# Edge weights of a graph layer in two fp32r parts instead of three bf16 parts

## The chip, the core and the metric

The kernel runs on one core of a Trainium2 chip. The metric is the device time of one execution in microseconds (us). The kernel before took 1157.63 us, the median of 3 runs (1155.49 to 1160.7).

The engines are named as in the profile: PE is TensorE's matrix product, PEld its weight load, DVE VectorE, ACT ScalarE, POOL GpSimd, SP SyncE.

## The reference

The reference is a chain of four residual layers over x, 1250 nodes by 1024 values. The change touches the first one, a graph layer. With xn the layer norm of x:

```python
h = sigmoid(xn @ wenc.T + benc)                      # 1250 x 500
h2 = h @ conv_weight
msgs = h2[src] * edge_weight[:, None]                # 20000 edges
agg = segment_sum(msgs, dst, num_segments=1250)
hout = agg + h @ lin_weight.T
x = x + hout @ wdec.T + bdec
```

The edges are sorted by dst. Then follow an int8 product with `rhs`, a second graph layer (four steps over the same edges, each edge counted once and weighed by a tanh of node values) and a gated feed-forward layer.

## The kernel before, in words

**The edges as two matrices.** Instead of gathering rows for 20000 edges, the kernel builds two dense matrices over (source, target): `edges[:, 0:10, :]` holds the sum of the edge weights between two nodes, `edges[:, 10:20, :]` (also called `counts`) holds how many edges there are. A source node is split in s = src // 125 and src % 125. The 20000 edges are cut in CH = 160 chunks of 125, one edge on each partition. Since dst is sorted, the targets of a chunk lie in a window of W = 22 columns. For one chunk:

- DVE makes two one-hots (`hots`, lines 680 and 682): a plain one, 125 x 125, from `src_lo`, and the window's, 125 x 220 (10 values of s by 22 targets), from `key`. Both compare a row of numbers `iota` (bf16) with one value for each partition.
- The weight of an edge is cut in three bf16 parts (lines 658 to 665). ACT multiplies the plain one-hot with parts 0 and 1 (`weigh`, line 1151, two instructions), POOL with part 2 (line 516).
- PE multiplies each of the three weighed one-hots with the window's one-hot into one half of a PSUM bank (line 1462), and the plain one-hot with it into the other half (line 1464): `chunk_product`, four products of 220 columns.
- DVE adds the bank, 440 columns, onto the window of both matrices (`add_chunk`, line 697). These adds must follow one another.

There are SLOTS = 4 slots of one-hots and four banks. PE starts chunk c when the add of chunk c - 4 is done (`chunk_added`), and when its one-hots are (`part01_ready`, `part2_ready`, `hot_ready`). On DVE the order is fixed: one-hots of chunk c, then the add of chunk c - 3. Every eighth chunk DVE also loads the start columns of eight windows into registers (line 689).

**Work beside the chunks.** PE's order is written out by hand: behind each chunk's four products comes one product of the dense layers (`dense_product`, f32). In the trace an f32 product is two MATMUL instructions. The dense products are the encoder's (line 1478, 416 or 418 columns; 24 of them are issued ahead of the chunks, between transposes of the layer norm, and 72 beside chunks 0 to 71), those of `conv` (line 1490, 500 columns, 40) and those of `lin` (line 1497, 500 columns, 32, then 250 columns, 16). ACT takes the results out of PSUM between its `weigh` instructions (lines 1160, 1163, 1167).

**Before the chunks.** DVE normalises tiles 0 to 3 of x (line 621), then prepares the edges (from line 648 to line 719; each small instruction waits for the one before it through the semaphore `prep`), makes the one-hots of chunks 0 to 3, and normalises tiles 4 to 9. PE transposes each tile (line 1451), ACT copies the transposes out (line 1144), takes square roots for the norms (line 1129) and fills the matrices with zeros (line 1135) in its remaining time.

**After the chunks** `edges_done` (line 758) releases PE's products of h2 with the edge matrix (line 1544, f32), and from there the rest of the program follows. Later stages use pairs of fp32r values, a high part rounded by ACT and a low part subtracted on POOL or DVE: line 1575 (decoder), line 1679 (second graph layer, products of 512 columns), line 1730 (feed-forward layer, 314 and 312 columns).

## Time and profile before

| | |
|---|---|
| median of 3 runs | 1157.63 us (1155.49 to 1160.7) |
| the profiled execution's own time | 1153.28 us |
| its span in the trace | 1151.5 us |
| TensorE clock granted, mean over the span | 0.999 |
| PE busy | 1114.1 us (97%) |
| DVE, ACT, POOL busy | 737.2 (64%), 538.8 (47%), 428.0 (37%) |
| first plain product of chunk 0 to the flag behind the last chunk | 46.0 to 228.7 us |

The profile is of one execution. Its own time is 1.8 us more than its span. A MATMUL record overlaps the next one, since matmuls are pipelined and their ends are modelled: what a product takes of PE's time is the distance from its start to the start of the next one, not the duration in its row. Some matmul records can be missing.

### The profile page before, as it was taken

What the parts mean: (1) busy time and instruction counts of PE and PEld (TensorE: products, weight loads), DVE (VectorE), ACT (ScalarE), POOL (GpSimd) and SP (SyncE); (2) the same over time, 40 slices, a digit from 0 to 9 for tenths busy, and PEclk for the clock granted to TensorE, in tenths of its full rate; (3) what the DMA queues carried; (4) which work ended last, traced back from release to release, by engine and by line L of the source; (5) the groups of instructions that cost most, each with busy time, mean ns of one, the idle gap of its engine ahead of it and who ended that gap; (6) DMA issues with size and microseconds to landing.
All of it is one profiled execution on the core that took longest, in us unless ns stands there. A gap on an engine that the chain in (4) does not pass through costs nothing.

```text
span 1151.5 us, 17002 instructions
## 1 busy us (share of the span) xinstructions
PE 1114.1 (97%) x5812; PEld 872.7 (76%) x5812; DVE 737.2 (64%) x1469; ACT 538.8 (47%) x1038; POOL 428.0 (37%) x394
## 2 busy tenths in 40 slices
PE   5999999999998999999999999999999999999997
PEld 3666555655576655578778777778999998999997
DVE  6888877867679877765884867757432347432222
ACT  8766666713058501344544645637533334533310
POOL 2133333392167011254444453662433323333331
PEclk9999999999999999999999999999999999999999
DMA  9100101062043200010000000000122221222234
GB/s 240 54 1 1 36 1 38 25 175 54 4 143 126 101 1 1 19 55 1 1 19 1 1 1 1 14 24 19 55 78 84 65 67 55 79 84 76 73 99 154
DMA packets 20576, 61.13 MB, mean 53 GB/s; under 512 B 2638, under 2 KB 6287, under 8 KB 20503
## 3 DMA queue, kind: packets, MB, share of 16 engines
q1 hardware_dynamic: 20503, 60.18, 17.6%
q8 instruction: 42, 0.69, 0.2%
q14 instruction: 31, 0.25, 0.1%
HBM read 55.06 MB, written 5.12 MB: 52 GB/s over the span
## 4 chain that ended last, share of the span: by engine, by line
PE 71%; issue 15%; DVE 8%; POOL 3%; ACT 3%; DMA 0%; DVEq 0%; SPq 0%; POOLq 0%; ACTq 0%
PE ps L1679 21%; PE ps L1730 14%; PE ps L1544 7%; PE ps L1598 6%; PE ps L1478 5%; PE ps L1462 4%; PE ps L1490 3%; PE ps L1497 3%; PE ps L1589 3%; POOL w_lo L563 3%; PE ps L1575 1%; DVE arena_high L621 1%; PE ps L1464 1%; PE ps L1451 1%; DVE st L603 1%
## 5 line engine op out<-in xcount | busy, mean ns | idle before, releaser
L1730 PE MATMUL ps<-x_hi,w_hi 128*128 128x314 f32 (+1 forms) x736 | 227.8, 310 | 2.7 <-POOL w_lo L563 2.5
L1730 PE MATMUL ps<-x_hi,w_lo 128*128 128x314 f32 (+1 forms) x736 | 226.0, 307 | 0.0
L1730 PE MATMUL ps<-x_lo,w_hi 128*128 128x314 f32 (+1 forms) x736 | 225.7, 307 | 0.0
L563 POOL TENSOR_TENSOR w_lo<-w_raw,w_hi 128x1024 fp32r<-128x1024 f32 x48 | 114.8, 2392 | 237.1 <-ACT w_hi L1295 235.0
L558 POOL TENSOR_TENSOR m_lo<-m_scratch,m_hi 125x500 fp32r<-125x500 f32 (+1 forms) x120 | 137.4, 1155 | 145.3 <-ACT m_hi L1304 145.1
L1679 PE MATMUL ps<-g_hi,m_hi 125*125 125x512 f32 x400 | 160.2, 401 | 2.2 <-DVE state L942 2.2
L1679 PE MATMUL ps<-g_lo,m_hi 125*125 125x512 f32 x400 | 158.3, 396 | 0.0
L1679 PE MATMUL ps<-g_hi,m_lo 125*125 125x512 f32 x400 | 157.9, 395 | 0.0
L1730 PEld LDWEIGHTS ps<-x_hi,w_hi 128*128 128x128 f32 x736 | 139.0, 189 | 3.3 <-issue 2.7
L1730 PEld LDWEIGHTS ps<-x_lo,w_hi 128*128 128x128 f32 x736 | 139.2, 189 | 0.0
L1730 PEld LDWEIGHTS ps<-x_hi,w_lo 128*128 128x128 f32 x736 | 139.0, 189 | 0.0
L1151 ACT ACTIVATE arena_high<-arena_high 125x125 bf16<-125x125 bf16 x320 | 109.7, 394 | 44.1 <-DVE arena_high L680 40.9
L1304 ACT ACTIVATE m_hi<-m_scratch 125x500 fp32r<-125x500 f32 (+1 forms) x120 | 66.3, 552 | 122.6 <-PE ps L1679 70.4
L697 DVE TENSOR_TENSOR arena_low<-ps,arena_low 125x440 f32 x160 | 98.6, 616 | 31.6 <-PE ps L1464 23.6
L516 POOL TENSOR_TENSOR arena_high<-arena_high 125x125 bf16<-125x125 bf16 x160 | 63.5, 398 | 135.5 <-DVE arena_high L680 135.5
L924 DVE TENSOR_TENSOR m_scratch<-ps,arena_low 125x500 f32<-125x500 f32 (+1 forms) x120 | 69.5, 584 | 68.1 <-ACT ps L1329 66.2
L1462 PEld LDWEIGHTS ps<-arena_high 125*125 125x125 bf16 x480 | 58.9, 137 | 65.5 <-issue 63.3
L1679 PEld LDWEIGHTS ps<-g_hi,m_hi 125*125 125x125 f32 x400 | 74.3, 186 | 22.9 <-issue 2.6
L1679 PEld LDWEIGHTS ps<-g_hi,m_lo 125*125 125x125 f32 x400 | 74.3, 186 | 19.0
L1679 PEld LDWEIGHTS ps<-g_lo,m_hi 125*125 125x125 f32 x400 | 74.5, 186 | 17.8 <-issue 0.2
L1544 PE MATMUL ps<-arena_low 125*125 125x500 f32 (+1 forms) x240 | 84.5, 513 | 2.0 <-DVE flag L758 2.0
L1478 PE MATMUL ps<-arena_low,arena_high 128*125 128x416 f32 (+1 forms) x192 | 82.1, 528 | 1.2 <-ACT arena_low L1144 1.2
(185 smaller groups left out, 1935.1 us busy)
## 6 DMA issues: line engine op xcount, KB each, us to landing
w_raw<-in_W_ffn SPq DMA_DIRECT2D x48, 512.0 KB, 3.5
arena_high<-in_x SPq DMA_DIRECT2D x10, 448.0 KB
arena_high<-in_rhs SPq DMA_DIRECT2D x8, 512.0 KB, 3.6
arena_low<-in_rhs SPq DMA_DIRECT2D x8, 512.0 KB, 4.0
arena_low<-in_x SPq DMA_DIRECT2D x7, 448.0 KB
out_x<-arena_low SPq DMA_DIRECT2D x1, 2240.0 KB
arena_low<-in_W SPq DMA_DIRECT2D x1, 2048.0 KB, 9.0
arena_high<-in_wenc_t SPq DMA_DIRECT2D x4, 500.0 KB, 10.1
```

The source lines that it names most:

```text
L558: pool.tensor_tensor(m_lo[0:TN, p % RING, m], m_scratch[0:TN, p % RING, m], m_hi[0:TN, p % RING, m].bitcast(F32), ALU.subtract).then_inc(l ...
L563: pool.tensor_tensor(w_lo[b][:], w_raw[raw][:], w_hi[b][:].bitcast(F32), ALU.subtract).then_inc(w_lo_set, 1)
L697: dve.tensor_tensor(window, bank(4 + b, 2 * NT * W).rearrange("p (a w) -> p a w", w=W), window, ALU.add).then_inc(chunk_added, 1)
L924: dve.tensor_tensor(m_scratch[0:TN, p % RING, 0:cnt * TN], tanh_slot(p, cnt * TN), counts16[:, s, t0 * TN:(t0 + cnt) * TN], ALU.mult).then ...
L1151: last = act.activation(lo_hot[b][:, p, 0:TN], lo_hot[b][:, 3, 0:TN], ACT.Copy, scale=w_part[:, p, bass.ds(c, 1)])
L1304: act.activation(m_hi[0:TN, p % RING, m], m_scratch[0:TN, p % RING, m], ACT.Copy).then_inc(hi_set, 1)
L1462: pe.matmul(bank(4 + b, NT * W), lo_hot[b][:, p, 0:TN], win_hot[b], start=(p == 0), stop=(p == 2), skip_group_check=True)
L1478: last = pe.matmul(bank(n % 4, cn), wenc[:, k, m * TN:(m + 1) * TN], xlnT[:, k, c0:c0 + cn], start=(k == 0), stop=(k == KD - 1))
L1544: last = pe.matmul(bank(a % 4, cn), h2[:, s, m * TN:(m + 1) * TN], edges[:, s, c0:c0 + cn], start=(s == 0), stop=(s == NT - 1))
L1598: last = pe.matmul(bank(input_bank(t)), xT[t % 2][:, k, :], w1[:, k, :], start=(k == 0), stop=(k == KD - 1))
L1679: last = pe.matmul(bank(t % ACCS), lhs[0:TN, slot, m], rhs_s[0:TN, s, :], start=(s == 0 and i == 0), stop=(s == NT - 1 and i == 2))
L1730: last = pe.matmul(bank(2 * b + g, cn, 128), lhs[w_at][:, w], rhs_s[operand][:, k, c0:c0 + cn], start=(k == 0 and j == 0), stop=(k == KD - ...
```

## The change

The edge weight is cut in two parts in place of three: a high part rounded to fp32r by ACT (`w_high`, one instruction of 125 x 160), and the rest, subtracted on DVE (`w_rest`). Eight instructions of DVE's preparation go, and one subtraction and a wait for ACT (`w_high_set`) come. The plain one-hot and the window's are written as fp32r, 4 bytes a value, by the same two DVE instructions from the same bf16 `iota`. ACT weighs the plain one-hot once, POOL once. PE makes three products of 220 columns for a chunk, all of fp32r. The slots are wider and lie elsewhere in the same arena. Nothing behind the chunks is changed.

```diff
--- before.py
+++ after.py
@@ -222,18 +222,18 @@
         e_int = columns(0, 2).bitcast(I32).rearrange("p (a c) -> p a c", a=2)
         e_f = columns(2, 2).rearrange("p (a c) -> p a c", a=2)
         e_w = columns(4)
-        w_part = columns(5, 3).rearrange("p (a c) -> p a c", a=3)
-        src_lo, s0, s1, s2, key0, key = (columns(8 + i) for i in range(6))
-        base_i = columns(14).bitcast(I32)
+        w_rest = columns(6)
+        s0, s1, s2, key, src_lo, key0 = (columns(i) for i in (7, 8, 9, 10, 0, 1))
+        base_i = columns(2).bitcast(I32)
+        w_high = own("w_high", o_f + 5 * CH, [128, CH])
         extremes = at(o_d, 2 * CH).rearrange("p (a c) -> p a c", a=2)
         reduced = at(o_d + 2 * CH, 2 * CH).rearrange("p (a c) -> p a c", a=2)
-        as_bf16 = at(o_d + 4 * CH, CH // 2).bitcast(BF16)
-        hot_words = 252 + NT * W // 2
-        o_hot = [o_e + 3 * D, o_e + 3 * D + hot_words, o_f + 15 * CH, o_f + 15 * CH + hot_words]
-        assert len(o_hot) == SLOTS and 2 * hot_words <= D and o_hot[3] + hot_words <= ARENA
-
-        lo_hot = [at(o, 252).bitcast(BF16).rearrange("p (a s) -> p a s", a=4) for o in o_hot]
-        win_hot = [at(o + 252, NT * W // 2).bitcast(BF16) for o in o_hot]
+        o_hot = [o_e + 3 * D, o_e + 3 * D + 384, o_f + 11 * CH, o_f + 11 * CH + 384]
+        o_win = [o_e + 3 * D + 768] + [o_f + 11 * CH + 768 + b * 224 for b in range(3)]
+        assert len(o_hot) == SLOTS and o_win[0] + NT * W <= o_f and o_win[3] + NT * W <= ARENA
+
+        lo_hot = [own(f"lo_hot{b}", o, [128, 3, 126]) for b, o in enumerate(o_hot)]
+        win_hot = [own(f"win_hot{b}", o, [128, NT * W]) for b, o in enumerate(o_win)]
 
 
 
@@ -352,8 +352,9 @@
         ld_wg = [sem("ld_wg0"), sem("ld_wg1")]
         ld_block = [sem("ld_block0"), sem("ld_block1")]
         consts = sem("consts")
-        matrices_zero, plain_ready, part01_ready, part2_ready, deg_rows = (
-            sem("matrices_zero"), sem("plain_ready"), sem("part01_ready"), sem("part2_ready"), sem("deg_rows"))
+        matrices_zero, plain_ready, high_ready, rest_ready, deg_rows = (
+            sem("matrices_zero"), sem("plain_ready"), sem("high_ready"), sem("rest_ready"), sem("deg_rows"))
+        w_high_set = sem("w_high_set")
 
         ln_var, ln_std, ln_step, ln_out = sem("ln_var"), sem("ln_std"), sem("ln_step"), sem("ln_out")
         turned, turned_out = sem("turned"), sem("turned_out")
@@ -513,9 +514,9 @@
                 with pool.Fori(0, CH - SLOTS + 1, SLOTS) as c:
                     for b in range(SLOTS):
                         pool.wait_ge(plain_ready, j * CH + c + b + 1)
-                        pool.tensor_tensor(lo_hot[b][:, 2, 0:TN], lo_hot[b][:, 3, 0:TN],
-                                           w_part[:, 2, bass.ds(c + b, 1)].to_broadcast([TN, TN]),
-                                           ALU.mult).then_inc(part2_ready, 1)
+                        pool.tensor_tensor(lo_hot[b][0:TN, 1, 0:TN], lo_hot[b][0:TN, 2, 0:TN].bitcast(F32),
+                                           w_rest[:, bass.ds(c + b, 1)].to_broadcast([TN, TN]),
+                                           ALU.mult).then_inc(rest_ready, 1)
 
             pool.wait_ge(edges_done, 1)
             pool.tensor_tensor(deg_sum_rows, counts[:, 0, 0:N], counts[:, 1, 0:N], ALU.add).then_inc(deg_rows, 1)
@@ -654,14 +655,8 @@
             then(dve.tensor_scalar(s2, s1, -MAGIC, None, ALU.add))
             then(dve.scalar_tensor_tensor(src_lo, s2, -float(TN), e_f[:, 0, :], ALU.mult, ALU.add))
             then(dve.tensor_scalar(key0, s2, float(W), 1.0, ALU.mult, ALU.add))
-            rest = e_w
-            for p in range(3):
-                then(dve.tensor_copy(as_bf16, rest))
-                then(dve.tensor_copy(w_part[:, p, :], as_bf16))
-                if p < 2:
-                    left = [s0, s1][p]
-                    then(dve.tensor_tensor(left, rest, w_part[:, p, :], ALU.subtract))
-                    rest = left
+            dve.wait_ge(w_high_set, 1)
+            then(dve.tensor_tensor(w_rest, e_w, w_high[0:TN, :].bitcast(F32), ALU.subtract))
 
             dve.wait_ge(prep_max, 1)
             then(dve.tensor_tensor(s0, reduced[:, 0, :], reduced[:, 1, :], ALU.add))
@@ -677,9 +672,9 @@
 
             def hots(c, b):
 
-                dve.tensor_scalar(lo_hot[b][:, 3, 0:TN], iota[0:TN, 0:TN], src_lo[:, bass.ds(c, 1)], None,
+                dve.tensor_scalar(lo_hot[b][0:TN, 2, 0:TN], iota[0:TN, 0:TN], src_lo[:, bass.ds(c, 1)], None,
                                   ALU.is_equal).then_inc(plain_ready, 1)
-                dve.tensor_scalar(win_hot[b], iota[0:TN, :], key[:, bass.ds(c, 1)], None,
+                dve.tensor_scalar(win_hot[b][0:TN, :], iota[0:TN, :], key[:, bass.ds(c, 1)], None,
                                   ALU.is_equal).then_inc(hot_ready, 1)
 
             start_regs = [dve.alloc_register(f"start{b}") for b in range(STARTS)]
@@ -1147,10 +1142,8 @@
 
             def weigh(c, b, i):
                 act.wait_ge(plain_ready, i + 1)
-                for p in range(2):
-                    last = act.activation(lo_hot[b][:, p, 0:TN], lo_hot[b][:, 3, 0:TN], ACT.Copy,
-                                          scale=w_part[:, p, bass.ds(c, 1)])
-                last.then_inc(part01_ready, 1)
+                act.activation(lo_hot[b][0:TN, 0, 0:TN], lo_hot[b][0:TN, 2, 0:TN].bitcast(F32), ACT.Copy,
+                               scale=w_high[0:TN, bass.ds(c, 1)].bitcast(F32)).then_inc(high_ready, 1)
 
             def group_out(n):
                 act.wait_ge(mm, n + 1)
@@ -1175,6 +1168,9 @@
                     zero(*ROOT_ZEROS[2])
                 for half in range(2):
                     turned_copy(t, half, (4 if t >= EARLY else 0) + 2 * (t % 2) + half)
+                if t + 1 == EARLY:
+                    act.wait_ge(ld_edges, 3 * LANDED)
+                    act.activation(w_high[0:TN, :], e_w, ACT.Copy).then_inc(w_high_set, 1)
                 zero(*ZEROS_AT.get(t, (0, 0)))
                 for c in WEIGH_AT.get(t, ()):
                     weigh(c, c, c)
@@ -1455,13 +1451,13 @@
             pe.wait_ge(consts, 8)
 
             def chunk_product(b, i):
-                pe.wait_ge(part01_ready, i + 1)
-                pe.wait_ge(part2_ready, i + 1)
+                pe.wait_ge(high_ready, i + 1)
+                pe.wait_ge(rest_ready, i + 1)
                 pe.wait_ge(hot_ready, i + 1)
-                for p in range(3):
-                    pe.matmul(bank(4 + b, NT * W), lo_hot[b][:, p, 0:TN], win_hot[b],
-                              start=(p == 0), stop=(p == 2), skip_group_check=True)
-                pe.matmul(bank(4 + b, NT * W, TN, NT * W), lo_hot[b][:, 3, 0:TN], win_hot[b],
+                for p in range(2):
+                    pe.matmul(bank(4 + b, NT * W), lo_hot[b][0:TN, p, 0:TN], win_hot[b][0:TN, :],
+                              start=(p == 0), stop=(p == 1), skip_group_check=True)
+                pe.matmul(bank(4 + b, NT * W, TN, NT * W), lo_hot[b][0:TN, 2, 0:TN], win_hot[b][0:TN, :],
                           start=False, stop=True, skip_group_check=True).then_inc(chunk_sum, 1)
 
             def dense_product(i):
```

## Rows read from the trace of the kernel before

**Rows 1.** The page: busy time, share of the span and instructions of each engine.

```profile
PE 1114.1 (97%) x5812; PEld 872.7 (76%) x5812; DVE 737.2 (64%) x1469; ACT 538.8 (47%) x1038; POOL 428.0 (37%) x394
```

**Rows 2.** Windows of three stretches: engine, busy us, (x instructions); granted clock; DMA share, GB/s.

```profile
46.00:125.00 79.00, 78.94 (x435) 51.70 (x433) 69.23 (x216) 57.38 (x161) 28.27 (x72) 1.00 0.05 14
125.00:214.00 89.00, 88.65 (x433) 51.70 (x434) 69.40 (x216) 58.09 (x163) 28.57 (x73) 1.00 0.08 24
214.00:229.00 15.00, 12.97 (x95) 11.13 (x94) 13.21 (x43) 11.44 (x33) 5.35 (x14) 1.00 0.08 16
```

**Rows 3.** Critical chain in time, two kinds of chunk: start, us, piece.

```profile
46.27 0.72 PE ps L1478 x2
...
121.66 0.71 PE ps L1478 x2
...
126.80 0.85 PE ps L1490 x2
...
212.90 0.85 PE ps L1497 x2
```

**Rows 4.** The same chain: three weighed edge products of one chunk.

```profile
126.42 0.28 PE ps L1462 x3
```

**Rows 5.** Waits, 46 to 214 us: total, times, longest.

```profile
DVE arena_low L697 <- PE ps L1464: 23.4, 80, 1.7
```

**Rows 6.** Timeline of PE, fp32r products of 314 columns.

```profile
899.91 0.31 PE L1730 MATMUL ps<-x_hi,w_lo 128*128 128x314 f32 x1
...
902.51 0.31 PE L1730 MATMUL ps<-x_hi,w_lo 128*128 128x314 f32 x1
```

**Rows 7.** Timeline of PE, fp32r products of 512 columns.

```profile
520.70 0.40 PE L1679 MATMUL ps<-g_hi,m_hi 125*125 125x512 f32 x1
...
521.88 0.39 PE L1679 MATMUL ps<-g_hi,m_lo 125*125 125x512 f32 x1
```

**Rows 8.** Timeline of PE weight loads, eight in a row of 4-byte values.

```profile
32.95 0.84 PEld L1451 LDWEIGHTS ps<-ident,arena_high 125*128 125x128 f32 x8 [0.54 <-DVE arena_high L621]
```

**Rows 9.** Timeline of DVE, one period where DVE waits for nothing.

```profile
217.42 0.25 DVE L680 TENSOR_SCALAR arena_high<-iota,arena_high 125x125 bf16<-125x125 bf16 x1
217.58 0.27 DVE L682 TENSOR_SCALAR arena_high<-iota,arena_high 125x220 bf16<-125x220 bf16 x1
217.76 0.61 DVE L697 TENSOR_TENSOR arena_low<-ps,arena_low 125x440 f32 x1
218.29 0.25 DVE L680 TENSOR_SCALAR arena_high<-iota,arena_high 125x125 bf16<-125x125 bf16 x1
```

**Rows 10.** Groups by form, DVE, 126 to 214 us.

```profile
L682 DVE TENSOR_SCALAR arena_high<-iota,arena_high 125x220 bf16<-125x220 bf16 x72 | 19.5, 271 | 0.0
L680 DVE TENSOR_SCALAR arena_high<-iota,arena_high 125x125 bf16<-125x125 bf16 x71 | 17.8, 250 | 0.0
```

**Rows 11.** One line, a tensor_scalar from f32 to f32: min/median/max ns.

```profile
L916 DVE TENSOR_SCALAR arena_high<-ident,dot_a x40: 269/278/1296, 449.5 to 739.7; 125x125 f32<-125x125 f32 x40
```

**Rows 12.** Groups by form, POOL, 126 to 214 us.

```profile
L516 POOL TENSOR_TENSOR arena_high<-arena_high 125x125 bf16<-125x125 bf16 x72 | 28.6, 398 | 60.4 <-DVE arena_high L680 60.4
```

**Rows 13.** Groups by form, POOL, 400 to 900 us.

```profile
L558 POOL TENSOR_TENSOR m_lo<-m_scratch,m_hi 125x250 fp32r<-125x250 f32 x40 | 29.4, 737 | 47.1 <-ACT m_hi L1304 47.1
```

**Rows 14.** Timeline before the chunks, all engines.

```profile
19.36 0.24 DVE L659 CAST arena_high<-arena_high 125x160 bf16<-125x160 f32 x1
...
19.85 5.89 ACT L1135 ACTIVATE arena_low<-ones 125x1275 f32<-125x1275 f32 x5
...
21.75 0.33 DVE L667 TENSOR_TENSOR arena_high<-arena_high 125x160 f32<-125x160 f32 x1
```

**Rows 15.** Timeline of POOL, first one-hot products.

```profile
27.70 0.76 POOL L516 TENSOR_TENSOR arena_high<-arena_high 125x125 bf16<-125x125 bf16 x2 [1.31 <-DVE arena_high L680]
```

**Rows 16.** Timeline of DVE, a one-hot beside them.

```profile
27.77 0.41 DVE L682 TENSOR_SCALAR arena_high<-iota,arena_high 125x220 bf16<-125x220 bf16 x1
```

**Rows 17.** Timeline of PE, transposes of the sixth tile.

```profile
35.26 1.07 PE L1451 MATMUL ps<-ident,arena_high 125*128 125x125 f32 x8 [1.24 <-DVE arena_high L621]
```

## The prediction

> **What bounds the kernel now.** I read the page first. PE is busy 97% of the span [rows 1], so time can come back only where PE itself works less, or where PE waits for the engine that the change relieves. The windows by stage say more: beside the chunks PE is busy 78.94 of 79.00 us and then 88.65 of 89.00 us, at the full granted clock, DVE about 69 of either [rows 2]. The last 15 us are another case: PE is busy 12.97, DVE 13.21.
>
> The chain in order of time gives the period of a chunk. The encoder's pieces start at 46.27 and at 121.66 us with 69 chunks between them, 1.093 us each; those of conv and lin at 126.80 and 212.90 us with 70 between them, 1.230 us each [rows 3]. Every piece of the chain here is PE's own. Inside a chunk, the four edge products run from 126.42 to 126.80 us: 0.38 us, 0.095 each, and the rest, 0.85, is the f32 dense product [rows 3, 4]. So the four products are work on the path, in full. DVE waits for PE before its add, 23.4 us in 80 waits that are long enough to be listed [rows 5]: it follows, it does not lead. Where nothing holds DVE it has a period of its own, 217.42 to 218.29, 0.87 us [rows 9]; that is under 1.093, but over what PE needs for the last 16 chunks, whose dense products are half as wide. There DVE leads.
>
> **PE's products (the main term).** Three products of 4-byte values take the place of four of bf16. No row shows fp32r at 220 columns. Two things bound such a product. One is its stream: from start to start 18 products of 314 columns take 2.60 us, 0.144 each [rows 6], and 5 of 512 take 1.18 us, 0.236 each [rows 7]; the line through both gives 0.101 at 220. The other is its weight load: eight loads of 4-byte values in a row take 0.84 us, 0.105 each [rows 8]. The larger counts: 0.105, and the chunk's three products take 0.315 in place of 0.38, 0.065 less. Ends: not dearer than bf16, 0.095 each, which saves 0.095 for a chunk; or no cheaper than at 314 columns, 0.144, which makes 0.43 and costs 0.05. I take 0.105, since the loads are rows of just this kind and the line is close under it. The break-even is 0.38 / 3 = 0.127 a product. For the 144 chunks that PE leads: 144 x 0.065 = 9.4 us less (ends 13.7 less, 7.6 more).
>
> A rule speaks against the 4-byte one-hots. The rows show a product of bf16 every 0.095 us with its 125-column load hidden [rows 4], and 4-byte loads at 0.105 [rows 8], so the wider type loses something on the load, but little. The Trainium skill, page "TensorE: Matmul & The Clock Gate", sections "LDWEIGHTS (loading the stationary operand)" and "Weight-path perf modes", has a load take its columns over 1.2 GHz and grants the fast load to no fp32 operand, and only to 128 weights: 125 / 1.2 = 104 ns for either type. By that (an estimate from the page) three products take 0.312, 0.068 less, 9.8 us in the sum; the trace agrees for 4-byte loads and disagrees for bf16, which the page would also hold to 104.
>
> **DVE's one-hots.** They now write 4 bytes. L680 takes 250 ns for 125 columns, L682 271 for 220 [rows 10]. The nearest row is L916, the same instruction from f32 to f32, 125 columns, median 278 [rows 11]: 28 ns more at 125, thus in proportion 49 at 220, 0.077 for a chunk. DVE's own period goes from 0.87 to 0.95, still under PE's new 1.03 (encoder) and 1.165: hidden, with 0.08 to spare in the encoder's part. The register load at every eighth chunk comes on top; four banks let DVE be late by it. Lower end: nothing. Upper end: a one-hot that runs as slowly as the add does. A line through L680 and L682 leaves 0.22 us at no columns [rows 10], and the add takes 0.61 for 440 [rows 9], which makes 0.9 ns a column: 0.33 and 0.42, +0.23 for a chunk. In the last 16 chunks, where DVE leads, some 12 periods with one-hots lengthen: 12 x 0.077 = 0.9, with a bit of contention 1.0 us more (ends 0 and 2.8).
>
> From 125 to 220 columns the bf16 one-hot grows by 21 ns, 0.22 ns a column [rows 10]. The Trainium skill, page "VectorE: DVE Perf Modes", section "What auto-detection actually checks", has the fastest mode only where input and output are both 16-bit, and half its pace for one SBUF input of another type. By it a column costs 0.22 ns more: 345 columns, an estimate of 0.076 for a chunk. L916 against L680 agrees (28 ns for 125 columns).
>
> **ACT and POOL.** ACT weighs once in place of twice; it is not on the chain, so I put the relief at nothing. POOL's product takes 398 ns [rows 12] and becomes one of 4-byte values: such a one takes 737 at 250 columns [rows 13], so between 0.4 and 0.5 at 125. POOL is idle 60.4 us of 88 in this stretch [rows 12], which hides it; without that cover it would add 0.1 a chunk. What could bite is that the two disturb each other: L682 took 0.41 in place of 0.27 when POOL was at work [rows 15, 16]. In steady state POOL starts when L682 ends and is done before DVE's next one-hot if the period is 0.95 or more; it is tight only in the last 16 chunks.
>
> **The preparation.** Between 19.36 and 21.75 us DVE runs the eight instructions that go, 2.39 us [rows 14]. In their place it waits for ACT's `w_high`. ACT is free for it at 19.85, where it now goes on with zeros [rows 14]; with some 0.3 for 160 columns and 0.4 for the subtraction and its wait, L667 starts at about 20.6, 1.15 earlier. Queued behind DVE's new wait are the window keys, four pairs of one-hots (4 x 0.077 = 0.3 more) and the norms of tiles 4 to 9; behind ACT's new instruction the zeros, 0.3 later, which have until the first add. PE waited 1.24 us for the norm of the sixth tile [rows 17], so it gains the net 0.8 (ends 0 and 1.2); the tiles behind it are chained to it through ACT.
>
> **Sum:** -9.4 - 0.8 + 1.0 = -9.2 us. The profiled execution's own time was 1153.3, span 1151.5: it would be 1144.1. The median of the runs shown is 1157.6, 4.3 above it; I forecast that: 1148.4, say 1148. After the flag all waits are relative, so the gain stays.
>
> **The rivals.**
> - *fp32r at 220 columns takes the f32 rate.* The slower side. No product of fp32r under 312 columns is in this trace; the narrower 4-byte products are all f32 and cost 0.85 at 500 columns [rows 3], 0.374 at 220. Then a chunk takes 3 x 0.374 - 0.38 = 0.74 more, 144 times, 107 us, and the last 16 chunks 16 x 0.68 = 11 us more: 1157.6 + 118 - 1 = 1275. It decides from 0.127 a product on. Against it: cost falls nearly in proportion from 512 to 314 columns [rows 6, 7]. For it: 314 is far from 220, and nothing says where this ends. Chance 0.14.
> - *It stays at the price of 314 columns*, 0.144: +7.6 - 0.8 + 1.0, 1165. Chance 0.08. Between it and mine, 0.115 to 0.13 a product, the result is within 0.5%: 0.08.
> - *DVE becomes the bound.* With +0.23 its period is 1.10: 72 chunks at +0.007, 72 at -0.065, 12 periods at +0.23, and 0.9 of the preparation's 1.15 eaten: +0.5 - 4.7 + 2.8 - 0.2 = -1.6, 1156. Against: L916 is fast. For: it writes f32, not fp32r, and reads no bf16. Chance 0.10.
> - *It doesn't do what it says*: a product of fp32r issued as two instructions would show as six MATMULs a chunk; this is the first rival by another way.
>
> **How the numbers follow.** Mine has 0.60. Faster by over 0.5% (5.8 us, about what a measurement of this kernel can tell from no change): mine and a little of the bf16 price, 0.62. Within: 0.08 and DVE's rival, less a bit, 0.17. Slower: 0.14 and most of 0.08, 0.21. The lower end is 0.095 a product: -13.7 - 1.2 + 0.9 = -14, with the scatter of the median 1142. The upper end goes past DVE's rival and most of the 314-column price, to 1163; out of it lies the f32 rate.
>
> **What the profile after would show.** Chunk periods of 1.03 and 1.165 us in the chain; three MATMULs of 220 columns about 0.105 us apart; L680 near 0.28 and L682 near 0.32; DVE still waiting for PE before its add, a little less; a period of 0.95 before the flag; the flag at about 219.5 us. Wrong would be: starts more than 0.127 apart, a DVE that no longer waits in the encoder's part, or a flag that comes earlier while the end doesn't.

## The result and the profile after

| | before | changed |
|---|---|---|
| median | 1156.00 us (5 runs, 1155.49 to 1160.7) | 1146.75 us (5 runs, 1146.1 to 1148.13) |
| the profiled execution's own time, span | 1153.28, 1151.5 us | 1146.10, 1144.3 us |
| TensorE clock granted, mean over the span | 0.999 | 0.996 |
| first plain product of chunk 0 to that of chunk 159 | 180.06 us | 171.60 us |
| first plain product to the flag | 46.0 to 228.7 us | 44.56 to 218.95 us |

The ratio is 0.9923 [0.9907, 0.9938]: 0.8% faster, 9.25 us between the medians. A later series of six runs beside seventeen of the kernel before gave 0.9922 [0.9907, 0.9938], with 8.25 us between its medians.

The page of the changed kernel, busy time by engine:

```profile
PE 1107.3 (97%) x5652; PEld 871.3 (76%) x5652; DVE 743.7 (65%) x1462; ACT 493.5 (43%) x879; POOL 427.2 (37%) x394
```

PE's busy time fell by 6.8 us [rows 1] and DVE's rose by 6.5 (737.2 before); PE still fills 97%. Windows of three stretches (engine, busy us, (x instructions); granted clock; DMA share, GB/s): encoder, conv and lin, the last chunks to the flag.

```profile
44.50:121.00 76.50, 76.03 (x369) 51.84 (x369) 74.34 (x220) 37.73 (x90) 28.46 (x73) 1.00 0.07 18
121.00:205.00 84.00, 84.00 (x366) 51.23 (x365) 75.95 (x217) 37.39 (x90) 28.02 (x72) 1.00 0.07 21
205.00:219.00 14.00, 11.82 (x68) 8.48 (x66) 12.73 (x38) 6.76 (x17) 4.33 (x12) 1.00 0.07 13
```

In conv and lin PE is busy for all 84.00 us, and in the encoder's part for 76.03 of 76.50. DVE is busy 74.34 of 76.50 us in the encoder's part, 97% for some 88% before, and 75.95 of 84.00 us in conv and lin, 90% for some 78% [rows 2]. In the last 14 us it leads, as before. The chain in order of time (start, us, piece), the encoder's and conv's and lin's periods:

```profile
44.83 0.71 PE ps L1474 x2
...
46.89 0.71 PE ps L1474 x2
...
126.57 0.85 PE ps L1486 x2
...
201.18 0.85 PE ps L1493 x2
```

Two periods from 44.83 to 46.89 are 1.03 us each; 64 from 126.57 to 201.18 are 1.166 each. In [rows 3] they were 1.093 and 1.230. The same chain, pieces of the chunk whose dense pair starts at 126.57:

```profile
127.42 0.21 PE ps L1458 x2
127.63 0.11 PE ps L1460
127.74 0.84 PE ps L1486 x2
```

The three edge products take 127.74 - 127.42 = 0.32 us and the dense pair 0.85 (0.84 in the next chunk), where four bf16 products took 0.38 [rows 4] and the dense pair 0.85 [rows 3].

Groups by form, from 46 to 205 us (busy us, mean ns of one | idle before, releaser):

```profile
L692 DVE TENSOR_TENSOR arena_low<-ps,arena_low 125x440 f32 x145 | 89.4, 616 | 9.7 <-PE ps L1460 0.7 <-issue 0.2
L1145 ACT ACTIVATE lo_hot<-lo_hot,w_high 125x125 fp32r<-125x125 f32 x146 | 58.1, 399 | 69.3 <-DVE lo_hot L675 69.3
L517 POOL TENSOR_TENSOR lo_hot<-lo_hot,arena_high 125x125 fp32r<-125x125 f32 x145 | 56.5, 390 | 120.1 <-DVE lo_hot L675 120.1
...
L677 DVE TENSOR_SCALAR win_hot<-iota,arena_high 125x220 fp32r<-125x220 bf16 x145 | 47.4, 327 | 0.0
...
L675 DVE TENSOR_SCALAR lo_hot<-iota,arena_high 125x125 fp32r<-125x125 bf16 x144 | 40.0, 277 | 0.0
```

The one-hots take 277 and 327 ns, where [rows 10] had 250 and 271. POOL's product of 4-byte values takes 390, not more than the 398 of [rows 12]. ACT weighs once for a chunk, 399 ns. The waits of the same stretch (total, times, longest):

```profile
DVE arena_low L692 <- PE ps L1460: 0.7, 1, 0.7
```

Of 23.4 us in 80 listed waits [rows 5] one is left. The 9.7 us of idle time before the adds are not spread evenly. The group of the add in the encoder's part (46 to 121 us), then in that of conv and lin (126 to 203 us):

```profile
L692 DVE TENSOR_TENSOR arena_low<-ps,arena_low 125x440 f32 x73 | 44.9, 616 | 1.6 <-PE ps L1460 0.7 <-issue 0.2
L692 DVE TENSOR_TENSOR arena_low<-ps,arena_low 125x440 f32 x67 | 41.4, 617 | 7.6
```

Beside conv and lin DVE is idle 7.6 / 67 = 0.11 us before each add, beside the encoder next to nothing. The timeline of DVE where nothing holds it:

```profile
207.07 0.28 DVE L675 TENSOR_SCALAR lo_hot<-iota,arena_high 125x125 fp32r<-125x125 bf16 x1
207.26 0.33 DVE L677 TENSOR_SCALAR win_hot<-iota,arena_high 125x220 fp32r<-125x220 bf16 x1
207.50 0.61 DVE L692 TENSOR_TENSOR arena_low<-ps,arena_low 125x440 f32 x1
208.03 0.28 DVE L675 TENSOR_SCALAR lo_hot<-iota,arena_high 125x125 fp32r<-125x125 bf16 x1
```

From 207.07 to 208.03 its period is 0.96 us (0.87 in [rows 9]), and 1.03 - 0.96 = 0.07 is what it has over in the encoder's part. This does not show as idle time, because rows of DVE overlap: here the add starts 0.24 us after L677 (207.26 to 207.50) although L677's row is 0.33 long. In the encoder's part the add starts 0.31 us after it (101.23 to 101.54 in the same view). So DVE still follows PE there, with little to spare.

The preparation, timeline of ACT and DVE:

```profile
19.46 0.35 ACT L1173 ACTIVATE w_high<-arena_high 125x160 fp32r<-125x160 f32 x1
...
19.91 0.32 DVE L659 TENSOR_TENSOR arena_high<-arena_high,w_high 125x160 f32<-125x160 f32 x1 [0.97 <-ACT w_high L1173]
...
20.27 0.32 DVE L662 TENSOR_TENSOR arena_high<-arena_high 125x160 f32<-125x160 f32 x1
```

DVE's eight instructions of 2.39 us [rows 14] are gone; in their place stands a wait of 0.97 us for `w_high` and one subtraction.

The first tiles of the chunks' part, timeline of PE, with the first plain product:

```profile
34.15 1.07 PE L1447 MATMUL ps<-ident,arena_high 125*128 125x125 f32 x8 [1.24 <-DVE arena_high L622]
...
44.56 0.27 PE L1460 MATMUL ps<-win_hot,lo_hot 125*125 125x220 f32 x1
```

The wait for the sixth tile's norm is as long as in [rows 17], 1.24 us, but ends 1.11 us earlier: the pause did not shrink, everything ahead of it moved.

The timeline of PE around the flag:

```profile
216.27 0.59 PE L1493 MATMUL ps<-arena_high 125*125 125x250 f32 x2
219.06 2.29 PE L1540 MATMUL ps<-arena_low 125*125 125x500 f32 x4 [2.20 <-DVE flag L753]
```

PE's chunks end at 216.86 us, and it waits 2.20 us for DVE's last adds and the flag (2.02 before): time at the end that PE can't use, which two of the experiments go for.

### The profile page after: what moved, and what is told of

The parts are those of the page before. It is cut to its first block, busy times and chain, and to the rows that moved or that the text cites. A ratio compares the mean times of both kernels' runs of the same rounds, so it can differ in the third digit from the quotient of the medians.

```text
span 1144.3 us, 16517 instructions
## 1 busy us (share of the span) xinstructions
PE 1107.3 (97%) x5652; PEld 871.3 (76%) x5652; DVE 743.7 (65%) x1462; ACT 493.5 (43%) x879; POOL 427.2 (37%) x394
## 4 chain that ended last, share of the span: by engine, by line
PE 70%; issue 15%; DVE 8%; POOL 3%; ACT 2%; DMA 0%; DVEq 0%; SPq 0%; POOLq 0%; ACTq 0%
PE ps L1675 21%; PE ps L1726 15%; PE ps L1540 8%; PE ps L1594 6%; PE ps L1474 5%; PE ps L1486 3%; PE ps L1585 3%; PE ps L1458 3%; POOL w_lo L564 3%; PE ps L1493 2%; PE ps L1447 2%; PE ps L1460 1%; DVE arena_high L622 1%; PE ps L1571 1%; DVE arena_low L826 1%
## 5 line engine op out<-in xcount | busy, mean ns | idle before, releaser
L1726 PE MATMUL ps<-x_hi,w_hi 128*128 128x314 f32 (+1 forms) x736 | 228.5, 310 | 2.7 <-POOL w_lo L564 2.5
L1726 PE MATMUL ps<-x_hi,w_lo 128*128 128x314 f32 (+1 forms) x736 | 226.8, 308 | 0.0
L1726 PE MATMUL ps<-x_lo,w_hi 128*128 128x314 f32 (+1 forms) x736 | 226.3, 307 | 0.0
L1726 PEld LDWEIGHTS ps<-x_hi,w_hi 128*128 128x128 f32 x736 | 139.6, 190 | 3.3 <-issue 2.7
L1726 PEld LDWEIGHTS ps<-x_lo,w_hi 128*128 128x128 f32 x736 | 139.8, 190 | 0.0
L1726 PEld LDWEIGHTS ps<-x_hi,w_lo 128*128 128x128 f32 x736 | 139.6, 190 | 0.0
L1458 PE MATMUL ps<-win_hot,lo_hot 125*125 125x220 f32 x320 | 113.2, 435 | 0.0
L517 POOL TENSOR_TENSOR lo_hot<-lo_hot,arena_high 125x125 fp32r<-125x125 f32 x160 | 62.5, 391 | 127.7 <-DVE lo_hot L675 127.7
L1458 PEld LDWEIGHTS ps<-win_hot,lo_hot 125*125 125x125 f32 x320 | 59.3, 188 | 59.8 <-issue 56.2
L1145 ACT ACTIVATE lo_hot<-lo_hot,w_high 125x125 fp32r<-125x125 f32 x160 | 63.6, 399 | 74.7 <-DVE lo_hot L675 74.7
```

The costliest lines, as they stand in the source:

```text
L517: pool.tensor_tensor(lo_hot[b][0:TN, 1, 0:TN], lo_hot[b][0:TN, 2, 0:TN].bitcast(F32), w_rest[:, bass.ds(c + b, 1)].to_broadcast([TN, TN]), ...
L1145: act.activation(lo_hot[b][0:TN, 0, 0:TN], lo_hot[b][0:TN, 2, 0:TN].bitcast(F32), ACT.Copy, scale=w_high[0:TN, bass.ds(c, 1)].bitcast(F32) ...
L1458: pe.matmul(bank(4 + b, NT * W), lo_hot[b][0:TN, p, 0:TN], win_hot[b][0:TN, :], start=(p == 0), stop=(p == 1), skip_group_check=True)
L1726: last = pe.matmul(bank(2 * b + g, cn, 128), lhs[w_at][:, w], rhs_s[operand][:, k, c0:c0 + cn], start=(k == 0 and j == 0), stop=(k == KD - ...
```

## The experiments

Diffs are against the changed kernel, but for the second, which is against the kernel before. Times are medians. "Period" is from one chunk's plain product to the next one's.

**Four fp32r products.** The rest's product is made twice, so its sum counts twice.

```diff
-                for p in range(2):
+                for p in (0, 1, 1):
```

> The changed kernel with one product more for each chunk: the product of the rest is made twice, so that four fp32r products of 220 columns stand where three do (the edge matrix holds the rest's share twice). Theory (the gain is PE's work, 0.109 us for each product in the changed kernel's trace): 0.109 x 144 = +15.7 us on 1146.8, so 1162.5; chunk periods 1.14 and 1.275; nothing in the last 16 chunks, where DVE's period of 0.96 leads over PE's 0.86. Rival (the gain came from ACT's single weighing and DVE's shorter preparation, with PE only following): within 3 us of the changed kernel.

Measured: 1164.41 us, ratio to the kernel before 1.0070 [1.0046, 1.0093]; periods 1.137 and 1.275 us. Its chain (start, us, piece):

```profile
131.10 0.84 PE ps L1486 x2
131.95 0.32 PE ps L1458 x3
132.27 0.11 PE ps L1460
132.38 0.85 PE ps L1486 x2
```

One period is 132.38 - 131.10 = 1.28 us. A fourth product adds 1.275 - 1.166 = 0.109 in conv and lin and 1.137 - 1.029 = 0.108 in the encoder; the flag comes at 235.78, 16.8 us later. From the first to the last plain product it takes 187.32 us, 15.7 more than the changed kernel's 171.60, which is the 144 x 0.109 that was expected. The other 1.2 us stand ahead of the chunks (first plain product at 45.78 for 44.56). There the weight loads of L1474 start 0.70 us apart up to 24.1 us and 0.35 apart from 24.7 us on, while the changed kernel has 0.35 all through: a slower start of this execution. So a further fp32r product costs 0.109 us. The time is 1.9 us over the expected 1162.5. With four of them the change would have lost: what pays is that there is one product fewer, not that the type is cheap.

**Three bf16 products.** The kernel before without its third part, which is left out of the sum.

```diff
-                for p in range(3):
+                for p in range(2):
 ...
-                              start=(p == 0), stop=(p == 2), skip_group_check=True)
+                              start=(p == 0), stop=(p == 1), skip_group_check=True)
```

> The kernel before with the product of the third bf16 part left out on PE (POOL still makes that one-hot; the third part of the weight is missing from the edge matrix). Theory: 0.094 x 144 = -13.6 us on 1156, so 1142.4; periods 1.00 and 1.135. That is 4.4 us under the changed kernel's 1146.8: 3 x (0.109 - 0.094) x 144 = 6.5 for the dearer fp32r products, less the 1.5 us that the changed kernel gained ahead of the chunks, and with DVE's shorter last 16 chunks. Rival (ACT's two weighings or POOL lead as soon as PE is quicker): a period that stays over 1.05 in the encoder's part, 1150 or more.

Measured: 1144.06 us, ratio 0.9905 [0.9881, 0.9928]; periods 0.998 and 1.136 us. Its chain:

```profile
126.67 0.19 PE ps L1462 x2
126.86 0.09 PE ps L1464
126.96 0.85 PE ps L1490 x2
```

Three bf16 products take 126.96 - 126.67 = 0.29 us. The change can be read as two steps, each with its period of its own: one product fewer, 1.093 to 0.998 (-0.095), then three of bf16 become three of fp32r, 0.998 to 1.029 (+0.031). In conv and lin the steps are -0.094 and +0.030. A third of what the missing product gives is paid back to the wider type. The rival, that ACT or POOL leads as soon as PE is quicker, shows in one chunk only: the fifth plain product is followed by the sixth after 1.43 us, with a wait of PE for a DVE add (0.25 us). The time is 2.7 us under the changed kernel's 1146.75, where 4.4 were expected.

**176 columns.** The products go over 176 of 220 columns; the sums of two of ten source groups are left out.

```diff
-                    pe.matmul(bank(4 + b, NT * W), ... win_hot[b][0:TN, :],
+                    pe.matmul(bank(4 + b, 176), ... win_hot[b][0:TN, 0:176],
-                pe.matmul(bank(4 + b, NT * W, TN, NT * W), ... win_hot[b][0:TN, :],
+                pe.matmul(bank(4 + b, 176, TN, NT * W), ... win_hot[b][0:TN, 0:176],
```

> The changed kernel with each edge product over the first 176 of the 220 window columns (the sums of two of the ten source groups are left out); weight loads, one-hots and adds as they are. If the weight load of 4-byte values sets the distance between two such products (0.105 to 0.109 us), nothing changes: 1146.8, periods 1.03 and 1.165. If the stream of columns sets it (0.45 ns a column), each product is 0.020 us shorter: 3 x 0.020 x 144 = -8.6, 1138, periods 0.97 and 1.105.

Measured: 1147.35 us, ratio 0.9923 [0.9901, 0.9944]; periods 1.029 and 1.166, those of 220 columns. Its chain:

```profile
127.07 0.86 PE ps L1486 x2
127.94 0.19 PE ps L1458 x2
128.13 0.11 PE ps L1460
128.24 0.86 PE ps L1486 x2
```

A fifth fewer columns, and the period (127.07 to 128.24) and the distance from the plain product to the dense one (0.11) are what they were. The chain puts 0.02 us less on the first two products and 0.01 more on the dense pair, but the ends of matmuls are modelled, so where one piece ends and the next starts is less sure than the period. So the stream does not set the price of an fp32r product here; what is left, and does not depend on the streamed columns, is the load of 125 columns of 4-byte weights. The prices of 0.144 at 314 columns [rows 6] and 0.236 at 512 [rows 7] are over it and grow with the columns, so they are put down to the stream, and their line says nothing under the 239 columns or so (an estimate) at which it passes 0.109.

**The window's one-hot twice.** DVE makes a bf16 copy of it that nobody reads, from the fifth chunk on. The line that places `spare_win` is left out here.

```diff
+                if not isinstance(c, int) or c >= SLOTS:
+                    dve.tensor_scalar(spare_win[b % 2], iota[0:TN, :], key[:, bass.ds(c, 1)], None,
+                                      ALU.is_equal)
```

> The changed kernel with one DVE instruction more for each chunk from chunk 4 on: the window's one-hot is also made in bf16 into a spare place that nobody reads (0.18 us from start to start). It asks how far DVE is from leading. Theory (DVE's own period is 0.96): it becomes 1.14, over PE's 1.03 in the encoder's 72 chunks and under 1.166 in those of conv and lin: 0.11 x 70 = +7.9, 0, and 0.18 x 12 = +2.2 in the last 16, so +10 on the changed kernel, 1157. Rival (DVE already shares the lead beside conv and lin too): 0.18 x 144 + 2.2 = +28. Rival (DVE has much more to spare than its period says): +2.

Measured: 1158.70 us, ratio 1.0025 [1.0010, 1.0040]. The timeline of DVE in the encoder's part:

```profile
100.93 0.60 DVE L696 TENSOR_TENSOR arena_low<-ps,arena_low 125x440 f32 x1
101.45 0.27 DVE L676 TENSOR_SCALAR lo_hot<-iota,arena_high 125x125 fp32r<-125x125 bf16 x1
101.65 0.26 DVE L679 TENSOR_SCALAR arena_high<-iota,arena_high 125x220 bf16<-125x220 bf16 x1
101.83 0.32 DVE L681 TENSOR_SCALAR win_hot<-iota,arena_high 125x220 fp32r<-125x220 bf16 x1
102.08 0.60 DVE L696 TENSOR_TENSOR arena_low<-ps,arena_low 125x440 f32 x1
```

DVE's period is 102.08 - 100.93 = 1.15 us, and PE's chunks run at 1.15, not 1.03: DVE leads. It takes 16 chunks at 1.03 until it does, since one-hots made ahead run out first. In conv and lin the period stays 1.166, because 1.15 still fits. At the change from encoder to conv two chunks took 4.35 and 1.74 us, with this pause on PE:

```profile
126.94 1.17 PE L1490 MATMUL ps<-arena_high 125*125 125x500 f32 x1 [1.89 <-ACT arena_high L1157]
```

PE waits there for ACT's last result of the encoder. And the granted clock fell to half from 126.9 to 130.3 us, as this window shows (the column behind the busy times is the clock):

```profile
126.90:130.20 3.30, 3.25 (x6) 1.80 (x7) 2.21 (x8) 0.80 (x2) 0.99 (x2) 0.50 0.77 236
```

From the first to the last plain product the version takes 183.43 us, 11.8 more than the changed kernel: 6.6 in the encoder's 72 chunks (7.9 expected), 3.1 at the change to conv, which was not expected and in which the pause and the half clock are mixed, and 2.15 in the last chunks (2.2 expected).

So 0.19 us more on DVE is hidden where PE's chunk takes 1.166 and costs 0.12 a chunk where it takes 1.03. This is the rival in which DVE becomes the bound, and the changed kernel stands 0.07 us short of it in the encoder's part.

**ACT weighs twice.** A bf16 result that nobody reads takes ACT's relief away again. The line that places `spare_hot` is left out here.

```diff
+                act.activation(spare_hot[b][:, 0:TN], lo_hot[b][0:TN, 2, 0:TN].bitcast(F32), ACT.Copy,
+                               scale=w_high[0:TN, bass.ds(c, 1)].bitcast(F32))
```

> The changed kernel with ACT weighing twice for each chunk as before (a bf16 copy into a spare place that nobody reads, 0.29 us). It asks whether ACT's single weighing earned anything. Theory: only ahead of the chunks, where the weighings of chunks 0 and 1 stand in front of the roots and copies of the last two tiles: the first plain product comes 0.3 us later than in the changed kernel (44.56 to 44.9), and beside the chunks the periods stay 1.03 and 1.166. Rival (ACT's relief carried part of the gain beside the chunks): periods over these, or 2 us and more in the time.

Measured: 1147.96 us, ratio 0.9926 [0.9906, 0.9946]; periods 1.03 and 1.166. Against 1147.44 of the changed kernel in the same series this is +0.5 us, too little to be told from nothing. The periods settle the larger question: ACT's second weighing is hidden beside the chunks, but for one (1.26 us from the fifth plain product to the sixth, 0.23 more). Its first plain product came at 45.73 us, 1.2 late, but half the clock was granted there from 33.9 to 37.3 us, so it can't be compared with the changed kernel's. It can be with the next version, which is the changed kernel up to chunk 104 and had the same fall, from 34.0 to 37.4 us. Up to the ninth tile's transposes this run is 0.10 us ahead of it (43.28 against 43.38), at the tenth tile's 0.19 behind (44.60 against 44.41). The timeline of DVE between them, in this run and then in that version:

```profile
43.53 0.16 DVE L613 RECIPROCAL rstd<-std 125x1 f32<-125x1 f32 x1 [0.70 <-ACT std L1125]
43.34 0.16 DVE L614 RECIPROCAL rstd<-std 125x1 f32<-125x1 f32 x1 [0.41 <-ACT std L1126]
```

DVE waits 0.29 us longer for the root of the tenth tile, which stands behind the weighings on ACT. So ahead of the chunks the second weighing costs 0.29 us, as was expected.

**Four dense products held back.** From chunk 104 on every eighth chunk goes without a dense product, so that four more are left for the last sixteen chunks, where DVE leads and PE has time.

```diff
-    return SPREAD + c * (DENSE - SPREAD) // CH
+    late = min(max(c - LATE_FROM, 0) // 8, LATE_BY)
+    return SPREAD + c - (late if c <= CATCH_UP else late * (CH - c) // (CH - CATCH_UP))
```

with `LATE_FROM, LATE_BY, CATCH_UP = 104, 4, 144`.

> The changed kernel with another pacing of the dense products: from chunk 104 to 136 every eighth chunk has none behind it, and the four that are held back come behind chunks 144 to 156, where DVE's period (0.96) is longer than PE's (0.75). Theory (in the last 16 chunks DVE leads and PE idles, so PE work moved there is free): the last 16 chunks begin 4 x 0.84 = 3.4 us earlier and the flag behind the last chunk with them, 1143.4; PE's idle time before the flag nearly the same. Rival 1 (the path to the flag is bound elsewhere): no change, 1146.8. Rival 2 (DVE has too little to spare before chunk 144, at 1.165 less 0.105 for the skipped products): half the gain or less.

Measured: 1145.36 us (six runs, 1140.4 to 1148.17), ratio 0.9897 [0.9873, 0.9921]. From the first plain product to the flag it takes 172.5 us, the changed kernel 174.4 (218.95 - 44.56): 1.9 less, where 3.4 was expected: the last sixteen chunks do begin 3.4 us earlier (75.93 us from chunk 76 to 144 for 79.28), but take 1.7 us longer with the four products among them (14.59 for 12.92), so only half of the work moved there found PE idle. The pause before the flag stays, 1.98 us. Its profiled execution has four falls of the clock to half. Its interval overlaps that of the changed kernel, which was timed in other series, so the gain is shown by the trace and not by the time.

**Eight dense products behind the chunks.** Every eighth chunk from the 88th on goes without one, and those eight stand between the last chunk and the flag.

```diff
-    return SPREAD + c * (DENSE - SPREAD) // CH
+    return DENSE if c == CH else SPREAD + c - min(max(c - LATE_FROM, 0) // 8, LATE_BY)
```

with `LATE_FROM, LATE_BY = 80, 8`.

> The pacing of the dense products taken further: from chunk 80 on every eighth chunk has none, until eight are held back, and all eight, with the last one, come behind the last chunk's edge products (nine of 250 columns, 3.8 us). Theory: PE has dense work while DVE makes its last adds, so of the pause of PE before the flag (2.2 us, in the earlier pacing 2.0) about 1 is left, for ACT's last copy; PE never waits beside the chunks. Against the changed kernel: 16 chunks without waiting 1.7, the pause 1.1, so -2.8, 1144; and with a shorter pause the clock may stay up behind the flag. Rival: DVE, which leads beside the last eight chunks, ends its adds later than PE its products: half of that.

Measured: 1143.32 us (five runs, 1140.44 to 1144.99), ratio 0.9879 [0.9859, 0.9898]. The timeline of PE at the flag:

```profile
215.66 16.59 PE L1541 MATMUL ps<-arena_low 125*125 125x500 f32 x39 [0.56 <-ACT arena_low L1161]
```

The chunks' last plain product comes at 211.02 us (216.16 in the changed kernel), the eight dense products run while DVE adds the last chunks, and PE's pause is 0.56 us in place of 2.20 (about 1 was expected). The products that need the flag begin at 215.66 in place of 219.06. The flag itself comes at 213.77 us, 5.2 earlier than in the changed kernel; the last 1.9 us before 215.66 are no longer a wait for it, but the end of the held-back products and ACT's copy of their result. This version beats both kernels: in one series it is 4.1 us under the changed kernel (1147.44), with the ranges of the runs apart, and 12.4 under the kernel before. That it beats the four products held back is not shown by the times, whose intervals overlap.

**The changed kernel again**, with no edit, in one series with the two doubled helpers and the eight dense products behind the chunks.

> The changed kernel once more, as the base for the others of this job: ratio to the kernel before 0.992. If the two short falls of TensorE's granted clock in its first trace (220.5 and 814.5 us, each behind a pause of PE of 2.2 and 2.5 us) belong to the execution and not to the change, they come in some executions of both kernels, and the mean clock of both spreads over 0.995 to 0.999; if they belong to the change, only the changed kernel shows 0.996 and less.

Measured: 1147.44 us (six runs, 1146.56 to 1148.24); the kernel before, seventeen runs, 1155.69 (1152.95 to 1159.96). The mean clock of the kernel before spreads over 0.992 to 0.999, that of the changed kernel over 0.993 to 0.996. The periods are those of the first trace (171.61 us from the first to the last plain product).

## Why the prediction was right, step by step

The forecast was 1148, the median 1146.75 and later 1147.44. It was -9.2 us on the 1157.63 that was known then; on 1156.00, the median with two more runs, the same step gives 1146.8.

**The bound** was read rightly: each 0.1 us added to or taken from the edge products went through to the period in full, in both directions (+0.108 and +0.109 with a fourth, -0.095 and -0.094 without one), and within some 2 us to the end.

**The price of a product** was the term of the most weight, and it was mis-sized a little. Forecast 0.105, measured 0.109 (0.108 in the encoder), so three take 0.327 where 0.315 was forecast. One step to 0.105 was a misreading: 0.84 us [rows 8] run from the start of the first load to the end of the last, and a load's row is longer than the distance to the next one; from start to start the third to the eighth load are 0.107 apart. That the periods came out as forecast nevertheless, 1.03 and 1.166, has a second reason, which the weight loads show. Timeline of PEld, one chunk of the changed kernel, then one of the kernel before:

```profile
127.26 0.19 PEld L1458 LDWEIGHTS ps<-win_hot,lo_hot 125*125 125x125 f32 x1 [0.23 <-issue]
127.36 0.19 PEld L1460 LDWEIGHTS ps<-win_hot,lo_hot 125*125 125x125 f32 x1
127.47 0.30 PEld L1486 LDWEIGHTS ps<-arena_high 125*125 125x125 f32 x2
```

```profile
127.49 0.23 PEld L1462 LDWEIGHTS ps<-arena_high 125*125 125x125 bf16 x2 [0.28 <-issue]
127.68 0.14 PEld L1464 LDWEIGHTS ps<-arena_high 125*125 125x125 bf16 x1
127.77 0.30 PEld L1490 LDWEIGHTS ps<-arena_high 125*125 125x125 f32 x2
```

Beside conv and lin, from load to load, both kernels have two long distances of 0.42 us each behind the dense pair's second load and the first edge load; these 0.84 us go with the dense pair's columns (0.70 beside the encoder, whose products have 416 or 418 in place of 500). The rest are short: after the change three, of 0.107 to 0.110 us, 0.325 together; before it four, of which three follow bf16 loads with 0.094 and one lies between the dense pair's own two 4-byte loads with 0.107, 0.389 together (means over 62 chunks). The first edge product's load is hidden behind the dense pair in both. So the sum had 0.010 us too little on the side of the new products and 0.009 too little on the side of the old ones, 0.38 for 0.389, and the two stand against each other: 0.064 saved for the forecast 0.065. That is luck. The same loads say why three bf16 products made fp32r cost 0.030 and not 3 x 0.014: only two of the short distances get longer. Of the two grounds given, the load and the line through the streams, 176 columns show that only the load was one. The line gave nearly the same number by chance; at 176 columns it would give 0.101 - 44 x 0.00046 = 0.08, and the distance was 0.11. The Trainium skill's rule (page "TensorE: Matmul & The Clock Gate", section "LDWEIGHTS (loading the stationary operand)") makes it 104 ns for 125 columns of either type (an estimate, its rule being the columns over 1.2). For 4-byte weights the trace is near it with 109; for bf16 the distance is 95 at the same 125 columns, and if the rule held for bf16 too, the step from three bf16 to three fp32r products would have cost nothing. It costs 0.031 a chunk.

From the first to the last plain product the step was -9.4 + 1.0 = -8.4; measured 171.60 - 180.06 = -8.46. Up to chunk 144 it is -9.2 and behind it +0.7.

**The one-hots**: forecast 278 and 320 ns, measured 277 and 327; DVE's period 0.95, measured 0.96. "DVE still waiting for PE before its add, a little less" was wrong in size: the listed waits went from 23.4 us to 0.7. The prediction put 0.08 us to spare in the encoder's part and did not say what a wait of that size looks like in the view. It named "a DVE that no longer waits in the encoder's part" as a sign of being wrong, and by the listed waits this sign is there; the period of 0.96 and the run with the window's one-hot twice, which had 16 chunks at 1.03 before DVE led, show that DVE was nevertheless not the bound. The last chunks: PE goes seven periods of 0.75 and then at DVE's 0.96, before at 0.81 throughout; from the plain product of chunk 144 to the flag it takes 15.7 us for 14.8, +0.9 for the forecast +1.0.

**ACT and POOL.** POOL's product did not get dearer (390 for 398), where 400 to 500 was forecast; its cover was not needed. ACT's relief was put at nothing. Beside the chunks that holds, as the run in which it weighs twice shows by its periods. Ahead of them a further 0.34 us appears between the sixth tile's transposes (-1.11) and the first plain product (-1.45), and ACT's weighings of the first chunks lie just there. The run that weighs twice has 0.29 of it back, as its comparison with the next version shows. So the relief was worth 0.3 us, where nothing was forecast.

**The preparation**: `w_high` at 19.46 and 0.35 long, the subtraction at 19.91, L662 at 20.27 where about 20.6 was forecast. The sixth tile's transposes start 1.11 us earlier for the forecast 0.8. Of this 0.39 is already there at 15.92 against 16.31 us, ahead of any changed instruction, and belongs to the execution; the step itself gave 1.11 - 0.39 = 0.72. Two more traces bear this out: from the first instruction on the edges to the sixth tile's transposes it takes 18.95 us in the kernel before and in its version with three products, 18.23 in both traces of the changed kernel. In the time the step can't be seen, since it is smaller than what separates runs of one kernel.

**The flag**: forecast about 219.5, measured 218.95; -9.73 us for the forecast -9.2.

**"After the flag all waits are relative, so the gain stays"** is the step that did not hold in this pair of profiles: the spans differ by 7.2, not 9.7. Windows of the changed kernel (the column behind the busy times is the granted clock):

```profile
221.00:223.50 2.50, 2.50 (x4) 1.00 (x3) 2.48 (x1) 0.00 (x0) 2.42 (x2) 0.50 1.04 279
814.60:817.80 3.20, 3.20 (x14) 3.20 (x13) 0.96 (x2) 3.01 (x5) 0.81 (x1) 0.50 0.57 169
```

And the first of the same windows of the kernel before:

```profile
221.00:223.50 2.50, 2.50 (x21) 2.21 (x20) 2.39 (x9) 1.94 (x8) 1.02 (x3) 1.00 0.00 0
```

At 220.5 and at 814.5 us PE was granted half its clock, 1.2 in place of 2.4 GHz, for 3.4 us each. The distance between the two traces goes from 9.7 to 8.0 us over the first fall and from 8.7 to 7.2 over the second: 1.7 and 1.5 us, which is half of 3.4 each. The first fall follows the pause before the flag, 2.20 us, the second a pause of 2.48 us ahead of L1726's products. The kernel before has both pauses (2.02 and 2.47 us) and in its profiled execution neither fall, which its mean clock of 0.999 says too. That execution was an exceptional one of its kernel: of its seventeen later runs three had 0.999 (1152.95 to 1154.42 us), while the middle one had 0.996; the changed kernel's eleven had 0.993 to 0.996. So falls come without the change too; the kernel before without its third part had two in its profile, at 247.9 and 811.1 us. Where the medians are compared, both kernels carry them: 1156.00 - 1146.75 = 9.25 us, the forecast's 9.2, and 8.25 in the later series. In that series eight runs of the kernel before and three of the changed one have the same mean clock, 0.996; their medians, 1155.8 and 1146.6, are 9.2 apart. Between the profiled executions alone 1153.28 - 1146.10 = 7.18 remain. It was right to hang the forecast on the median and not on the profiled time. Whether the changed kernel falls a little more often than the one before stays open: a mean clock of 0.997 or more stands in nine of the kernel before's 28 later runs, in none of the changed kernel's eleven and in six of the 33 of its versions.

## What to carry to other kernels

Splitting an operand into fewer, wider parts pays by the count of products: price each type by its weight load and by its stream, and take the larger, from starts to starts and not from the length of a merged row. Here bf16 is 0.095 us and fp32r 0.109 us with 125 columns of weights and 220 streamed ones, so three replace four at a gain and four would lose. Before taking a helper engine as hidden, work out its own period against the new, shorter one of the leader: 0.07 us were left of what had been 0.22. And where the helper leads at the end, work of the leader that nobody waits for yet belongs behind the last chunk, which brought another 3.4 us in the trace.

## What the runs showed of the hardware that was not expected

- The distance of fp32r products with 125 columns of weights is 0.109 us at 220 and at 176 streamed columns alike; 0.144 at 314 [rows 6] and 0.236 at 512 [rows 7]. There is no jump to the f32 price down to 176 columns.
- A bf16 product with the same count of weight columns follows after 0.095 us, so the type alone moves the price, by 0.014 us. The f32 pair takes 0.84 us of stream beside either type, and between its own two loads lie 0.107 us; the load of the first edge product behind it is hidden.
- POOL multiplies 125 x 125 values of 4 bytes in 390 ns and the same number of bf16 in 398 [rows 12]; DVE's one-hot of 220 columns pays 56 ns for the wider output.
- TensorE's clock falls to half for 3.4 us behind pauses of PE of 1.9 to 2.5 us in some executions and not in others of the same kernel, 1.5 to 1.7 us lost each time. The pause of 2.47 to 2.49 us ahead of the feed-forward layer's products is in all ten profiles and is followed by a fall in eight. In the version with eight dense products behind the chunks the pause at the flag was 0.56 us; there was no fall at 220 us, but one from 247.8 us on, with PE busy 8.00 of the 8 us from 245 to 253. Seven of the ten profiles have such a fall between 247 and 271 us. So a pause just ahead is not needed for a fall.
